# Expert attention in one block: routing masks by one-hot products, score tiles of 32 rows, one increment a group

## What was changed

The layer norm, the routing and the attention of the expert stage become one block. The mask rows stay on the chip: TensorE turns them to 32 partitions, four times, ScalarE copies them once, and in each unit a one-hot matrix picks the unit's row. The scores of a unit are eight tiles of 32 rows, 64 tokens and 256 columns instead of four of 64 rows, 64 tokens and 512 columns, for the mask and the fp32 product alike; they take half of each of four banks, so there is one score buffer in place of two, and the products of unit n+1 wait for the subtraction of unit n. The spread keys have half the columns. Groups of matmuls in this stage and in the three attention stages behind it increment their semaphore once, by the last of them, where each matmul or each of several groups did before.

```diff
-        psS = [es.enter_context(nc.psum_tensor(f"scores{i}", [P, UCOL], F32)) for i in range(2)]
+        ps4 = es.enter_context(nc.psum_tensor("scores", [P, 4, 512], F32))
+        psS = [ps4[:, 2 * i:2 * i + 2, :].rearrange("p b c -> p (b c)") for i in range(2)]
...
-        logits = rt("logits", [P, TILES, E0])
-        layer_norm(K, "n3_", router=(w("rw"), E0, logits))
-        wtok = rt("wtok", [P, TILES, E0])
-
-        neg, batch = rt("neg", [P, TILES * E0, S], BF16), rt("batch", [P, P], BF16)
+        logits, wtok = rt("logits", [P, TILES, E0]), rt("wtok", [P, TILES, E0])
         Vbd = rt("Vbd", [P, 2, E0, PAIRS, TB, 2, HD + 1])
         bvb = rt("bvb", [P, E0, P])
+        pick, neg = rt("pick", [P, 32, S], BF16), rt("neg", [P, 2, TB, S], BF16)
+        onehot = rt("onehot", [P, 32])
+        G, groups = 4, TILES // 4
+        st6, mv, rstd = rt("st6", [P, TILES, 6]), rt("mv", [P, TILES, 2]), rt("rstd", [P, TILES])
+        xn = rt("xn", [P, TILES, D])
+        rx, ex, rank = rt("rx", [P, TILES]), rt("ex", [P, TILES, E0]), rt("rank", [P, TILES, E0])
+        less, negm = rt("less", [P, TILES, E0, E0]), rt("negm", [P, TILES * E0])
...
-            negT = sb("negT", [TILES * E0, P], BF16)
-            scratch = K.dram("hbm_negT", (TB, TILES * E0, S), BF16)
...
-                    sp.dma_start(scratch.rearrange("b r k -> r b k"), negT[:, :].rearrange("r (b k) -> r b k", b=TB)).then_inc(
-                        s["stored"], 16)
-                    sp.wait_ge(s["stored"], 16)
-                    sp.wait_ge(s["cleared"], 1)
-                    for r in range(2):
-                        sp.dma_start(neg[64 * r:64 * r + TB, :, :], scratch).then_inc(s["row"], 16)
...
-            U, TOTAL, TILE_S = E0, TILES * E0, 4
+            U, TOTAL, TILE_S = E0, TILES * E0, 1
...
-            RK = sb("RK", [P, 2, TB, 8, S])
+            RK = sb("RK", [P, 2, TB, 4, S])
...
-                                           bc(Ks[:, t % 2, e, :].rearrange("p (b k) -> p b k", b=TB).unsqueeze(2), [P, TB, 8, S]),
-                                           bc(w("mask8").unsqueeze(1).unsqueeze(3), [P, TB, 8, S]), ALU.mult).then_inc(
+                                           bc(Ks[:, t % 2, e, :].rearrange("p (b k) -> p b k", b=TB).unsqueeze(2), [P, TB, 4, S]),
+                                           bc(w("quadmask").unsqueeze(1).unsqueeze(3), [P, TB, 4, S]), ALU.mult).then_inc(
...
+                    pool.wait_ge(q["onehot"], 1)
+                    pool.tensor_copy(pick[:, :, :], bc(onehot[:, :].unsqueeze(2), [P, 32, S])).then_inc(q["pick"], 1)
...
+                    def turn_rows(g):
+                        pe.wait_ge(q["normed"], g + 1)
+                        wait(pe, q["copied"], g - 1)
+                        for i in range(G):
+                            last = pe.transpose(K.psS[g % 2][:, i * P:(i + 1) * P], xn[:, g * G + i, :], K.ident)
+                        last.then_inc(q["turned"], 1)
+
+                    def route(g):
+                        pe.wait_ge(q["copied"], g + 1)
+                        for t in range(g * G, (g + 1) * G):
+                            last = pe.matmul(K.psO[:, t * E0:(t + 1) * E0], xs(t), w("rw"), start=True, stop=True)
+                        if g == groups - 1:
+                            last.then_inc(q["logits"], 1)
+
+                    def masks():
+
+                        pe.wait_ge(q["negated"], 1)
+                        for r in range(4):
+                            for i in range(2):
+                                last = pe.matmul(K.psO[32 * r:32 * r + 32, i * P:(i + 1) * P], negm[:, 32 * i:32 * i + 32], K.ident,
+                                                 start=True, stop=True)
+                        last.then_inc(q["negturned"], 1)
...
-                        wait(pe, s["shifted"], n - 1)
+                        wait(pe, s["shifted"], n)
                         pe.wait_ge(s["qout"], t + 1)
                         pe.wait_ge(s["kbd"], n + 1)
-                        quarters = [(r, b) for b in range(TB) for r in range(2)]
-                        bank = lambda r, b: K.psS[n % 2][64 * b:64 * b + 64, r * 512:(r + 1) * 512]
-                        for r, b in quarters:
-                            rows = slice(64 * r, 64 * r + 64)
-                            pe.matmul(bank(r, b).rearrange("p (h k) -> p h k", h=8), batch[rows, 64 * b:64 * b + 64],
-                                      bc(neg[rows, n, :].unsqueeze(1), [64, 8, S]), start=True, stop=False,
+                        tiles = [(r, b, slice(32 * r, 32 * r + 32), slice(64 * b, 64 * b + 64)) for b in range(TB) for r in range(4)]
+                        bank = lambda r, cols: K.ps4[cols, r, 0:256]
+                        for r, b, rows, cols in tiles:
+                            pe.matmul(bank(r, cols).rearrange("p (h k) -> p h k", h=4), pick[rows, n % 32, :],
+                                      bc(neg[rows, n // 32, b, :].unsqueeze(1), [32, 4, S]), start=True, stop=False,
                                       skip_group_check=True)
-                        for r, b in quarters:
-                            rows = slice(64 * r, 64 * r + 64)
-                            pe.matmul(bank(r, b), QT[rows, t % 2, e, 64 * b:64 * b + 64],
-                                      RK[rows, n % 2, b, :, :].rearrange("p h k -> p (h k)"), start=False, stop=True,
-                                      skip_group_check=True).then_inc(s["scored"], 1)
+                        for r, b, rows, cols in tiles:
+                            last = pe.matmul(bank(r, cols), QT[rows, t % 2, e, cols],
+                                             RK[rows, n % 2, b, :, :].rearrange("p h k -> p (h k)"), start=False, stop=True,
+                                             skip_group_check=True)
+                        last.then_inc(s["scored"], 1)
...
                     biases()
+                    turn_rows(0)
+                    turn_rows(1)
+                    route(0)
                     queries(0)
+                    turn_rows(2)
+                    route(1)
+                    turn_rows(3)
+                    route(2)
+                    route(3)
                     keys(0)
                     values(0)
+                    masks()
+                    pe.wait_ge(q["pick"], 1)
+                    pe.wait_ge(q["negout"], 1)
                     score(0)
+                    pe.wait_ge(s["biasout"], 1)
...
+                    act.copy(neg[:, :, :, :], K.psO[:, 0:2 * P].rearrange("p (i b k) -> p i b k", i=2, b=TB)).then_inc(
+                        q["negout"], 1)
...
-                        sc = K.psS[n % 2][:, :].rearrange("p (h k) -> p h k", h=HEADS)
-                        pr = Pr[:, n % 2, :].rearrange("p (h k) -> p h k", h=HEADS)
-                        top = mx[:, n % 2, :]
+                        sc = K.ps4[:, :, 0:256].rearrange("p r (h k) -> p r h k", h=4)
+                        pr = Pr[:, n % 2, :].rearrange("p (r h k) -> p r h k", r=4, h=4)
+                        top = mx[:, n % 2, :].rearrange("p (r h) -> p r h", r=4)
...
+                    dve.tensor_reduce(onehot[:, :], K.ident.rearrange("p (r i) -> p i r", r=4), AX.X, ALU.add).then_inc(
+                        q["onehot"], 1)
+                    norm_stats(dve, q["stats"], st6, mv, K.X, groups, q["var"])
+                    for g in range(groups):
+                        dve.wait_ge(q["rstd"], g + 1)
+                        for t in range(g * G, (g + 1) * G):
+                            last = dve.tensor_scalar(xn[:, t, :], K.X[:, t, :], mv[:, t, 0:1], rstd[:, t:t + 1],
+                                                     ALU.subtract, ALU.mult)
+                        last.then_inc(q["normed"], 1)
...
+                    queries(0)
+                    ch = Chain(q["chain"])
+                    dve.wait_ge(q["logits"], 1)
+                    ch.link(dve, dve.tensor_tensor(logits[:, :, :], K.psO[:, 0:TILES * E0].rearrange("p (t e) -> p t e", t=TILES),
+                                                   bc(row("rb").unsqueeze(1), [P, TILES, E0]), ALU.add))
+                    ch.link(dve, dve.tensor_reduce(rx[:, :], logits[:, :, :], AX.X, ALU.max))
+                    dve.tensor_tensor(ex[:, :, :], logits[:, :, :], bc(rx[:, :].unsqueeze(2), [P, TILES, E0]),
+                                      ALU.subtract).then_inc(q["shifted"], 1)
+                    rank_columns(dve, ch, rank[:, :, :], less, logits, E0)
+                    ch.link(dve, dve.tensor_scalar(rank[:, :, :], rank[:, :, :], float(TOPK), None, ALU.is_lt))
+                    dve.tensor_scalar(negm[:, :], rank[:, :, :].rearrange("p t e -> p (t e)"), 1.0, -NEG0, ALU.subtract,
+                                      ALU.mult).then_inc(q["negated"], 1)
+                    keys(0)
...
-                            pe.matmul(K.psS[n % 2][64 * b:64 * b + 64, g * 512:(g + 1) * 512],
```

(132 more changed lines are left out.)

13 lines of the change are left out of this document (6 added, 7 removed).

## What the kernel has to compute

```python
logits = x @ router_w + router_b            # x is layer-normed
probs = softmax(logits); _, top2 = top_k(probs, 2)
for e in range(4):
    member = (top2 == e).any(-1)
    w_tok = where(member, probs[..., e], 0.0)
    q, k, v = x @ wq[e] + bq[e], x @ wk[e] + bk[e], x @ wv[e] + bv[e]    # 16 heads of 8
    att = einsum('bqhd,bkhd->bhqk', q, k) * 0.5
    att = softmax(where(member[:, None, None, :], att, -1e9))            # keys that chose e
    out += w_tok[..., None] * (einsum('bhqk,bkhd->bqhd', att, v) @ wo[e] + bo[e])
```

## Baseline

| what | before |
|---|---|
| time, median of 3 runs (lowest to highest) | 1328.22 us (1315.99 to 1328.44) |
| the profiled execution: its time, its span | 1319.49 us, 1317.7 us |
| TensorE matmul busy over the span; VectorE; ScalarE; GpSimd | 83%; 58%; 42%; 38% |
| first and last start of the expert stage's fp32 score products (L1297) | 446.8 us, 721.3 us |
| 560 to 640 us, inside the stage: busy PE, DVE, ACT, POOL; clock | 77.85, 61.02, 46.88, 51.17 us of 80; 1.00 |
| 430 to 447 us, ahead of the first unit: busy PE, DVE, ACT, POOL; clock | 8.85, 2.16, 1.24, 2.62 us of 17; 0.50 |

### Its profile

The page is one execution under the profiler, slowest core; times in us unless marked ns, Lnnn a source line. Parts: engine busy times, 40 slices in busy tenths (PEclk is TensorE's granted clock), DMA queues, the critical chain, the costliest instruction groups (busy, mean ns, idle before and its releaser), DMA issues. The chain is left out here.

```text
span 1317.7 us, 28607 instructions
## 1 busy us (share of the span) xinstructions
PE 1096.2 (83%) x11584; PEld 792.5 (60%) x11584; DVE 761.0 (58%) x1489; ACT 554.2 (42%) x997; POOL 504.5 (38%) x496
## 2 busy tenths in 40 slices
PE   5899999986764699999999599996999666677992
PEld 4788888864544467676766356663356445454872
DVE  2555555543954477777777468864588485711212
ACT  2555555541332265656555145552455233221220
POOL 1222222221464365566655422214043452163142
PEclk9999999997986799999999579996899687586996
DMA  7200000000000100000000000001952004111134
GB/s 232 109 1 1 1 1 1 1 1 0 1 1 0 34 2 2 2 2 2 2 2 2 1 2 2 2 2 72 370 137 66 33 3 131 33 44 48 48 101 116
DMA packets 38094, 53.11 MB, mean 40 GB/s; under 512 B 3174, under 2 KB 29416, under 8 KB 37576
## 3 DMA queue, kind: packets, MB, share of 16 engines
q1 hardware_dynamic: 35980, 47.02, 11.6%
q0 software_dynamic: 1984, 4.26, 1.0%
HBM read 29.11 MB, written 22.16 MB: 39 GB/s over the span
## 5 line engine op out<-in xcount | busy, mean ns | idle before, releaser
L1216 POOL TENSOR_TENSOR e_RK<-e_Ks,W 128x1024 f32<-128x1024 f32 x64 | 121.0, 1902 | 34.8 <-DVE e_Ks L1414 21.6
L1372 ACT COPY e_PT<-probsT 128x512 f32<-128x512 f32 x128 | 68.8, 589 | 109.4 <-PE probsT L1308 109.4
L1439 DVE TENSOR_REDUCE e_mx<-scores 128x16 f32<-128x1024 f32 x64 | 78.4, 1225 | 57.1 <-PE scores L1297 57.1
L494 POOL TENSOR_TENSOR c_P<-c_P,c_rl 128x1024 f32<-128x1024 f32 x32 | 60.7, 1897 | 129.7 <-DVE c_rl L623 129.7
L1322 PEld LDWEIGHTS mixed<-e_Vbd,e_PT 128*64 128x64 f32 x2048 | 64.9, 138 | 52.3 <-issue 48.7
L620 DVE TENSOR_REDUCE c_rl<-c_P 128x8 f32<-128x1024 f32 x32 | 39.0, 1220 | 81.9 <-ACT c_P L328 81.9
L520 PEld LDWEIGHTS misc<-c_xs,c_AQ 128*128 128x128 f32 x488 | 62.2, 194 | 35.0 <-issue 33.5
L1442 DVE TENSOR_TENSOR e_P<-scores,e_mx 128x1024 f32<-128x1024 f32 x64 | 78.4, 1225 | 6.5
L1308 PE MATMUL probsT<-W,e_P 128*128 128x128 f32 x512 | 69.1, 278 | 10.3 <-ACT e_P L1379 10.3
L1322 PE MATMUL mixed<-e_Vbd,e_PT 128*64 128x18 f32 x2048 | 71.3, 212 | 1.5 <-DVE e_o L1467 1.3
L544 PE MATMUL mixed<-c_PT,c_cs 128*128 128x512 f32 x128 | 68.0, 613 | 4.5 <-ACT c_RT L594 3.1
(11 more groups left out here) (345 smaller groups left out, 2511.2 us busy)
## 6 DMA issues: line engine op xcount, KB each, us to landing
hbm_dist<-u_Z SPq DMA_DIRECT2D x16, 768.0 KB, 6.6
u_S<-hbm_dist SPq DMA_DIRECT2D x64, 128.0 KB, 3.0
e_w<-in_w SPq DMA_DIRECT2D x12, 256.0 KB, 2.8
W<-in_wpack SPq DMA_DIRECT2D x1, 2489.0 KB, 12.6
hbm_slots<-r_blank SPq DMA_DIRECT2D x6, 350.0 KB, 6.0
e_xin<-hbm_slots SPq DMA_DIRECT2D x6, 350.0 KB
W<-in_wpack SPq DMA_DIRECT2D x1, 2048.0 KB, 8.6
hbm_results<-r_blank SPq DMA_DIRECT2D x1, 2048.0 KB, 11.9
```

The source lines that it names most:

```text
L1216: pool.tensor_tensor(RK[:, n % 2, :, :, :], bc(Ks[:, t % 2, e, :].rearrange("p (b k) -> p b k", b=TB).unsqueeze(2), [P, TB, 8, S]), bc(w(" ...
L1372: act.copy(PT[:, n % 2, half * 512:(half + 1) * 512], K.psT[:, half * 512:(half + 1) * 512]).then_inc(s["tcopied"], 1)
L1439: dve.tensor_reduce(top, sc, AX.X, ALU.max).then_inc(s["maxed"], 1)
```

## On the chip

Faster: a run takes 3.6% less time than it did.

| kernel | time, median | ratio to the kernel before, 95% interval |
|---|---|---|
| before | 1325.63 us (10 runs) | |
| after | 1275.21 us (10 runs) | 0.9635 [0.9602, 0.9669] |

The account below looks back on a forecast made before the run. TensorE was taken as the expert stage's limit, 77.85 us busy of 80. Shorter score products (19 us) and the earlier start (12 us) sum to -31 us, rounded to -32 us: 1296 us, range 1274 to 1314.

Parts of the forecast that it names:

- shorter score products in 64 units: Expert stage: eight tiles side by side cut mask and scores from 1.20 to 0.85 us a unit; 0.30 us kept, 19 us.
- an earlier start: Start of the expert stage: one block and no trip through DRAM bring first scores from 446.42 to near 434, 12 us less.
- nothing from increments and key spread: Single increments and GpSimd's halved key spread lie off the path and are worth nothing.
- the single score buffer as the danger: Expert stage: scores, maximum and subtraction in a row could make a unit about 4.7 us, adding 26 us, leaving 1342 us.
- exposure to the exponential: Expert units where ScalarE copies values first: shorter products expose TensorE to the exponential, so 0.30 of 0.35 us is kept.

## Looking back

### Why the prediction was right in its direction and in its range, and too small in its gain

The forecast was 1296 us, 32 us less than the 1328 us known then: 19 us from shorter score products in 64 units, 12 us from an earlier start, nothing from increments and key spread, and the single score buffer as the danger. The kernel took 1275.21 us, 48 us less by the ratio and barely above the lower end of the forecast range, 1274 us. The mechanism was right; the terms were too small, and one was missing.

**Main cause.** The smaller score tiles are the largest part. With four tiles of 64 rows for masks and scores put back into the changed kernel, together with the two score buffers and the keys spread over eight heads that belong to them, it took 1300.2 us instead of 1275.2 us, and the loop (first to last fp32 score product, 64 units of one tile and one expert) 276.3 us instead of 252.4 us. The keys over eight heads alone left kernel and loop as they were (1276.4 us, 252.6 us), and one buffer's wait added alone made the loop longer, by 1.3 us, not shorter, so the tiles are what is left. TensorE was the limit of that loop, busy 264 of 275 us; after, its busy time is 234 us of 253 us. The second part is the earlier start, 15.3 us, from joining the three blocks of the stage into one.

**The length of the scores: the step that was mis-sized.** The prediction priced mask and scores of a unit at 0.85 us, between the 38 ns an instruction of the causal stage and the 32 ns of the value products, and so a gain of 0.35 us of 1.20 us. They take 0.68 us, 28 ns for each of 24 instructions, and the gain is 0.52 us, 33 us over 64 units. The Trainium skill (TensorE: Matmul & The Clock Gate, "Measured speedup vs the span model") states that products in separate tiles of the array run side by side and that a pack lasts one product's length plus some 4 ns a tile. The trace agrees in kind, as 16 score instructions of 374 ns lie in 0.61 us, but the step from one to the next is larger here, some 16 ns (0.61 less 0.374 us over 15).

**What was given back.** The prediction kept 0.05 us a unit, 3 us in all, for exposure to the exponential. It was more: TensorE's busy time fell by 30.3 us, the loop by 22.1 us, and TensorE's idle time in it grew from 10.9 to 18.9 us, of which the waits for the exponential rose from 10.3 to 15.5 us and one wait for the single buffer is 2.7 us. Part is also that the loop now begins before the clock has risen: TensorE is granted 1.2 GHz for the first 9.9 us of the stage after, for 1.5 us before. The two errors point opposite ways, so it is partly luck that 22.1 us stand so near the 19 us that were forecast.

**The start.** Forecast: first scores near 434 us, 12 us earlier. Measured: 431.5 us, 15.3 us earlier, and 432.8 us with the old tiles in the one block, so the start belongs to the one block. From mask values to first scores it is 5.1 us instead of 17.5 us: before, the first product behind the trip through DRAM started 6.9 us after the mask values, and four groups of products then ran one after the other for 10.6 us; after, only the value product and the mask's turn are left. The statistics-to-ranking part also fell by 3.5 us, which the forecast had not counted.

**Nothing from the increments, nothing from GpSimd: held, as far as the runs can tell.** With the increments put back the kernel took 1274.2 us, with the keys spread over eight heads 1276.4 us, both within the spread of the changed kernel; single increments alone gave the kernel before 0.3% (0.05 to 0.55%). Eight increments in place of one delay VectorE's maximum in a unit by 0.18 us, about 26 ns for each of the seven more, but TensorE, the limit, starts its next products 0.54 us after the start of the scores either way, and the loop went only from 252.4 to 253.1 us. The Trainium skill (TensorE: Matmul & The Clock Gate, "The cost: per-tile semaphore tail") states 26.3 ns for each increment of a pack, since they follow one another. By that page, as an estimate, seven more in 64 units would cost 11.8 us if each delay lay on the path. The trace agrees with the price of one increment, but the reader pays it, and in this loop the reader is not the limit.

**The single buffer: the danger came in one unit only.** With 64-row score tiles and two buffers put back, adding the wait for the subtraction of the unit before left the ratio to the kernel before at 0.988, and the loop grew by 1.3 us. In the changed kernel itself TensorE waits for it 2.7 us at the second unit, where the pipeline is still filling, and 0.4 us once later. Value products, turns and projections cover subtraction, scores and maximum.

**What the forecast had no term for.** In the profiled executions 7.5 us of the 44.9 us fall behind the expert stage, where only the increments changed. 3.5 us of them lie in the masked cross attention, where TensorE stayed at 1.2 GHz for 15.0 us instead of 21.6 us; over eight kernels that stage took 120.1 to 128.6 us in step with this time, from 8.7 to 27.9 us. That this stage goes in step with the clock, and not with the increments, is shown; why the clock rose when it did in each kernel was not settled. 3.8 us more lie behind that stage, where the eight kernels spread from 431.7 to 437.8 us whichever increments they have; so these runs put none of the 7.5 us down to the increments. The kernel before, too, spreads over 13 us from run to run, and its profiled execution of 1319.5 us was one of the shorter ones, so the ratio's 48 us are 3 us more than the spans differ by.

### What to carry to other kernels

Where TensorE is the limit and its products use 64 rows, ask whether 32-row tiles with half the columns hold the same work: price them by the shortest packs that the trace shows, and then look for the engine that TensorE will wait for next. A single buffer in place of two cost this loop next to nothing, because other work of the same engine covers the round trip; an experiment that adds the wait alone tells this cheaply. A saving on an engine that is not the limit, as that of the increments for VectorE, can be real in the trace and worth nothing in the time. Before a few microseconds in an untouched stage are put down to a change, compare the granted clock at its start over several kernels.

### What was not expected of the hardware

Two kinds of product that follow each other directly did better with one tile shape: the weight loads of 64-row scores waited 0.23 us behind 32-row masks in each unit (15.0 us over 64), behind 64-row masks 1.1 us in the whole stage, and the kernel took 1308.3 us against 1300.2 us. The 24 mask and score instructions of 32 rows and 256 columns took 28 ns each, less than the 32 ns at which the value products of the same loop issue. The same scalar operation on the ranks took 1.47 us before, while GpSimd was clearing a buffer, and 0.20 us after; no run isolates why.
